# Two graph attention layers: layer 1's groups at the opening of a batch, and the turn of its first block at the end

## The edit

In an AB phase's first chunk the event list begins with a group of layer 1. Layer 0's maxima, exponentials, mean and first row values become events of that list (MAX, SUM, SPREAD, ROWS), with the second group behind them; the compares of these two groups stand between ScalarE's feature moves of blocks 2 and 3. The last block's parts (P, five instructions or pairs) and the scaling of layer 0's features (SCALE) stand among the first tiles. At a batch's end ScalarE normalizes two blocks of layer 1 right after it has moved layer 0's sums, and TensorE turns the first of them (T) ahead of the last two groups; y gets memory of its own for that. In the first chunk VectorE compares groups 6 and 10 in place of 0 and 1. The rows of layer 0 are spread through accA in place of accB.

```diff
+    OPENING_GROUPS = [6, 10]
...
-            if not last:
+            turn = [("T",)] if do_a and c == NC - 1 else []
+            if do_a and c == 0 and h < 3:
+                if h == 0:
+                    events += [g[0], ("MAX",), ("BITS", 0, 1), ("SUM",), ("SPREAD",), g[1], a[0], a[1], ("P", 0), a[2],
+                               ("SCALE", 1), ("ROWS",), g[2], ("P", 1), a[3], ("SCALE", 2), ("P", 2), ("A", G)]
+                    events += load + [("SCALE", 3), ("P", 3), ("A", G + 1), ("P", 4), g[3]] + eb
+                elif h == 1:
+                    events += [a[2], a[3], g[0], g[1], ("A", 2 * G)] + load + [g[2], g[3]] + eb
+                else:
+                    events += [a[1], a[2], g[0], g[1], a[3]] + load + [g[2], g[3]] + eb
+            elif not last:
                 events += [a[0], a[1], g[0], g[1]] + p1 + [a[2]] + load + p2 + [g[2], a[3]] + p3 + [g[3]] + eb
             else:
-                events += [a[0], a[1], a[2], a[3]] + ea + [g[0], g[1]] + load
+                events += [a[0], a[1], a[2], a[3]] + ea + [g[0], g[1]] + load + turn
                 events += [g[2], g[3]] + x1 + eb
...
-        vec = {"A": [], "AB": AB_GROUPS, "B": B_GROUPS}[kind]
+        vec = {"A": [], "AB": AB_GROUPS if c else OPENING_GROUPS, "B": B_GROUPS}[kind]
...
-    STEP_A_END = [("X1", 0), ("X2", 0), ("X3", 0)]
+    STEP_A_END = [("T",), ("X1", 0), ("X2", 0), ("X3", 0)]
...
-        y = part(AT_C, 2 * CH * F * 4, fp32).rearrange("p (s k f) -> p s k f", s=2, k=CH)
...
+        y = sb("y", [P, 2, CH, F])
...
+                def move_feature(t, k):
+                    act.wait_ge(S["feat_done"], CH * (NC * layer_index(ph, 0) + t) + (k + 1))
+                    nc.scalar.activation(S0[:, CH * t + k, :], accA[:, 2 + k % 2, 0:E0], ACT.Copy)\
+                        .then_inc(S["feat_moved0"], 1)
+                    if both and t >= 2:
+                        compare(kind, ph, 0, t - 2, [k])
...
                 if kind != "A":
-                    move_yt(1, 0)
-
-                    wait(act, S["x1_ready"], NC * ph + 1)
-                    norm(ph, 1, 1)
                     for t in range(1, NC):
...
-                        upto = min(i + (LEAD - 1 if i < G else LEAD), HG - 1)
+                        upto = min(i + (LEAD - 1 if i < G or i == HG - G - 1 else LEAD), HG - 1)
+                        if opening:
+                            upto = {0: 1, 1: 3}.get(i, upto)
...
                         nc.scalar.activation(numA[:, :, :], accA[:, :, 0:F + 1], ACT.Copy)\
                             .then_inc(S["a_moved"], 1)
-                    elif e == ("X1", 0) and c == NC - 1:
-
-
-                        if kind != "A":
-                            act.wait_ge(S["n_ready"], HG * (n - NC) + (NR + HG))
-                        norm(ph + 1, 1, 0)
+                        if c == NC - 1:
+                            norm(ph + 1, 1, 0)
+                            norm(ph + 1, 1, 1)
+                    elif e[0] == "T":
+                        move_yt(ph + 1, 1, 0)
...
+                    elif e[0] == "MAX":
+                        turn_max(kind, ph, 0)
+                    elif e[0] == "SUM":
+                        mean(kind, ph, 0)
+                    elif e[0] == "SPREAD":
+                        spread_rows(ph)
+                    elif e[0] == "ROWS":
+                        turn_rows(kind, ph, 0)
+                    elif e[0] == "T":
+                        pe.wait_ge(S["a_moved"], n + 2)
+                        turn_y(ph + 1, 1, 0)
```

More of the change, by code:

```diff
@@ L70, in order, with compared, vector_order @@
             eb = [("EB", h)] if do_b else []
-            if not last:
+            turn = [("T",)] if do_a and c == NC - 1 else []
[9 more added lines that the diff above has]
+            elif not last:
                 events += [a[0], a[1], g[0], g[1]] + p1 + [a[2]] + load + p2 + [g[2], a[3]] + p3 + [g[3]] + eb
             else:
-                events += [a[0], a[1], a[2], a[3]] + ea + [g[0], g[1]] + load
+                events += [a[0], a[1], a[2], a[3]] + ea + [g[0], g[1]] + load + turn
                 events += [g[2], g[3]] + x1 + eb
         return [e for e in events if e]
-    def compared(kind):
-        vec = {"A": [], "AB": AB_GROUPS, "B": B_GROUPS}[kind]
+    def compared(kind, c=1):
+        vec = {"A": [], "AB": AB_GROUPS if c else OPENING_GROUPS, "B": B_GROUPS}[kind]
         return vec, [i for i in range(HG) if i not in vec]
-    def vector_order(kind, events):
-        work = [e for e in events if e[0] in ("A", "G", "X1", "X2", "X3")]
-        own = compared(kind)[0]
+    def vector_order(kind, events, c):
+        work = [e for e in events if e[0] in ("A", "G", "X1", "X2", "X3", "MAX", "BITS", "SUM", "P")]
+        own = compared(kind, c)[0]
         out_order = []
@@ L94, in vector_order @@
                     out_order += [e]
-            elif e[0] in ("X1", "X2", "X3"):
+            elif e[0] not in ("G", "BITS"):
                 out_order += [e]
@@ L99, in vector_order @@
                 out_order += [("N", e[1], e[2]), ("S", e[1], e[2])]
-            if e[0] == "G" and e[1:] == (1, 0):
+            if e == ("G", 1, 0):
                 out_order += [("MEAN",)]
@@ L252, in compared_before @@
         def compared_before(kind, n, h):
-            own, theirs = [sum(i < G * h + G for i in part_) for part_ in compared(kind)[::-1]]
+            own, theirs = [sum(i < G * h + G for i in part_) for part_ in compared(kind, n % NC)[::-1]]
             before = compares_before(kind, n)
@@ L516, in norm @@
                         .then_inc(S["y_ready"], 1)
-            def features(kind, ph):
[L519 to L556, removed]
@@ new lines, in move_yt, with exps @@
+            def move_yt(ph, L, t):
+                f, s = NC * layer_index(ph, L) + t, t % 2
+                act.wait_ge(S["yt_turned"], f + 1)
+                wait(act, S["feat_done"], CH * (f - 1))
+                for k in range(KC):
+                    nc.scalar.activation(yT[:, s, k, :], accA[:, k, :], ACT.Copy,
+                                         accum_out=ysum[:, L, k, t:t + 1]).then_inc(S["yt_ready"], 1)
+            def exps(ph, L):
+                i = layer_index(ph, L)
+                act.wait_ge(S["chain"], 4 * i + 4)
+                if L == 0:
+                    nc.scalar.activation(v[0][:, :, :], dd[0][:, :, :], ACT.Exp, scale=LEAKY)\
+                        .then_inc(S["exp_ready"], 1)
+                else:
+                    nc.scalar.activation(v[1][:, :, :], dd[1][:, :, :], ACT.Exp, scale=LEAKY)
+                    nc.scalar.activation(wv[:, :, :], dd[1][:, :, :], ACT.Exp).then_inc(S["exp_ready"], 1)
+                    act.wait_ge(S["x2_ready"], H * NC * (ph - 1) + 1)
+                nc.scalar.activation(w[L][:, :, :], dd[L][:, :, :], ACT.Exp, scale=1 - LEAKY)
+                units = slice(H, H + 1) if L == 0 else slice(0, H)
+                nc.scalar.activation(R[:, units, :].rearrange("p u j -> p j u"), ss[L][:, :, :], ACT.Exp,
+                                     scale=-(1 - LEAKY)).then_inc(S["exp_ready"], 1)
+                act.wait_ge(S["exp_ready"], 2 * i + 2)
@@ new lines, in first_rows, with scale_features @@
+            def first_rows(ph):
+                act.wait_ge(S["rb_spread"], ph + 1)
+                nc.scalar.activation(Rb[:, H, :], accA[:, 0, :], ACT.Copy).then_inc(S["rb_made"], 1)
+            def scale_features(t):
+                for j in range(CH * t, CH * t + CH):
+                    nc.scalar.activation(S0[:, j, 0:F], S0[:, j, 0:F], ACT.Copy, scale=v[0][:, j, :])
+                js = slice(CH * t, CH * t + CH)
+                nc.scalar.activation(S0[:, js, F:F + 1], v[0][:, js, :], ACT.Copy).then_inc(S["hv_ready"], 1)
@@ L558, in features @@
+            def features(kind, ph):
+                both = kind == "AB"
+                def move_feature(t, k):
[4 more added lines that the diff above has]
+                        compare(kind, ph, 0, t - 2, [k])
                 if kind != "A":
-                    move_yt(1, 0)
@@ L561, in features @@
-                    wait(act, S["x1_ready"], NC * ph + 1)
-                    norm(ph, 1, 1)
                     for t in range(1, NC):
-                        move_yt(1, t)
+                        move_yt(ph, 1, t)
                         if t + 1 < NC:
                             norm(ph, 1, t + 1)
-                        elif kind == "AB":
+                        elif both:
                             norm(ph, 0, 0)
@@ L571, in features @@
                 if kind == "B":
-                    exps(1)
+                    exps(ph, 1)
                     move_rows(kind, ph, 1)
                     return
-                both = kind == "AB"
-                move_yt(0, 0)
+                move_yt(ph, 0, 0)
                 norm(ph, 0, 1)
                 if both:
-                    exps(1)
+                    exps(ph, 1)
                 for t in range(NC):
                     if t + 1 < NC:
```

(242 more changed lines are left out.)

82 lines of the change are left out of this document (5 added, 77 removed).

## What the kernel has to compute

```python
# layer 0
h = jnp.maximum(_layernorm(x, axis=-1), 0.0)
h = einsum('bnf,of->bno', h, W)
e = leaky_relu((h @ a_src)[:, :, None] + (h @ a_dst)[:, None, :], 0.2)
alpha = softmax(where(adj == 0, -1e9, e), axis=-1)
x = x + einsum('bij,bjo->bio', alpha, h)
# layer 1
h = jnp.maximum(_layernorm(x, axis=-1), 0.0)
f = (einsum('bni,oi->bno', h, W) + b).reshape(B, N, 4, 64)
logits = leaky_relu(s_src[:, :, None, :] + s_dst[:, None, :, :], 0.2)   # per head, from f
probs = softmax(where(adj[..., None] == 1, logits, -9e15), axis=2)
x = x + einsum('bijh,bjhc->bihc', probs, f).reshape(B, N, 256)
```

## Where the time went without the edit

| | |
|---|---|
| time, median of 3 runs | 2476.73 us (2473.46 to 2477.2) |
| profiled execution | 2473.74 us, span 2472.0 us |
| TensorE (PE) busy | 2242.0 us (91%) |
| VectorE (DVE) busy | 1941.4 us (79%) |
| ScalarE (ACT) busy | 1570.3 us (64%) |
| GpSimd (POOL) busy | 971.0 us (39%) |
| mean granted clock of TensorE | 0.972 of full speed |

### Its profile

One profiled execution on the slowest core, in us unless ns is written; L12 is line 12 of the kernel. 1 busy time (PEld: TensorE's weight loads), 2 busy tenths in 40 slices (PEclk: granted clock), 3 DMA queues, 4 the chain that ended last, 5 costly groups with the idle time before them and its releaser, 6 DMA issues. The chain is left out here.

```text
span 2472.0 us, 55957 instructions
## 1 busy us (share of the span) xinstructions
PE 2242.0 (91%) x22198; PEld 1997.5 (81%) x22198; DVE 1941.4 (79%) x3342; ACT 1570.3 (64%) x3162; POOL 971.0 (39%) x1293
## 2 busy tenths in 40 slices
PE   4998999989999899999999899998999989995776
PEld 3776988868887788878898698886888778884765
DVE  1558788788886888877888778878888688886997
ACT  4106666776665866667667666677666586664674
POOL 2111344514544154432544244451454415441466
PEclk9998999999999999999999899999999999998899
DMA  7761254324443144431443224442444314300110
GB/s 130 91 76 23 35 83 78 59 44 75 75 67 50 36 74 76 64 61 31 74 74 55 58 36 82 83 59 39 76 74 66 52 36 66 57 19 26 32 36 23
DMA packets 196580, 145.12 MB, mean 59 GB/s; under 512 B 142944, under 2 KB 144096, under 8 KB 196320
## 3 DMA queue, kind: packets, MB, share of 16 engines
q1 hardware_dynamic: 177888, 107.98, 18.3%
q0 software_dynamic: 18432, 33.56, 16.1%
HBM read 191.50 MB, written 50.66 MB: 98 GB/s over the span
## 5 line engine op out<-in xcount | busy, mean ns | idle before, releaser
L613 ACT ACTIVATE shared<-Rb,w 128x512 int8<-128x512 f32 x1728 | 1080.0, 721 | 333.2 <-DVE shared L1084 327.7
L802 PE MATMUL accA<-S,shared 128*128 128x257 f32 x4096 | 968.9, 389 | 37.0 <-DVE shared L1012 33.4
L802 PEld LDWEIGHTS accA<-S,shared 128*128 128x128 f32 x4096 | 768.0, 193 | 140.6 <-DVE shared L1012 40.9
L820 PE MATMUL accB<-Sw,shared 128*128 128x130 f16 x7680 | 749.0, 220 | 49.5 <-DVE shared L1088 45.4
L826 PE MATMUL accB<-Sv,shared 128*128 128x130 f16 x7680 | 749.4, 220 | 0.0
L1012 DVE SCALAR_TENSOR_TENSOR shared<-Rb,w,mask 128x512 f32<-128x512 f32 x512 | 446.1, 885 | 253.3 <-PE accA L802 239.2
L820 PEld LDWEIGHTS accB<-Sw,shared 128*128 128x128 fp8e4 x7680 | 521.1, 98 | 106.6 <-issue 75.0
L446 POOL TENSOR_TENSOR shared<-shared 128x520 f32<-128x520 f32 x128 | 165.3, 1291 | 953.3 <-ACT shared L658 940.4
L826 PEld LDWEIGHTS accB<-Sv,shared 128*128 128x128 fp8e4 x7680 | 514.6, 98 | 0.0
L1088 DVE TENSOR_TENSOR shared<-shared,mask 128x512 uint32<-128x512 uint32 x512 | 416.7, 814 | 10.4
L1084 DVE TENSOR_TENSOR shared<-shared,mask 128x512 uint32<-128x512 uint32 x432 | 324.6, 751 | 60.6 <-ACT shared L613 54.3
(11 more groups left out here) (97 smaller groups left out, 1669.0 us busy)
## 6 DMA issues: line engine op xcount, KB each, us to landing
Rb<-R_dram SPq DMA_DIRECT2D x152, 256.0 KB, 3.3
adj_bytes<-in_adj POOLq DMA_DIRECT2D x128, 256.0 KB, 5.3
xb<-in_x SPq DMA_DIRECT2D x32, 512.0 KB, 3.9
out<-xb SPq DMA_DIRECT2D x32, 512.0 KB, 2.8
mask<-adj_bytes SPq DMA_TRANSPOSE x128, 4.4
shared<-in_W SPq DMA_DIRECT2D x2, 256.0 KB, 3.0
R_dram<-R_rows SPq DMA_DIRECT2D x8, 32.0 KB, 1.8
a_cols<-in_a SPq DMA_DIRECT2D x8, 0.2 KB, 10.7
```

The lines of the kernel that those rows point to most:

```text
L613: last = nc.scalar.activation(cmp[:, slot, jj // 2, of_pair(jj % 2, 0, CI)], Rb[:, h, :], ACT.Sign, bias=w[1][:, JG * g + jj, h:h + 1], sc ...
L802: last = nc.tensor.matmul(accA[:, k, 0:F + 1], tiles[:, j % RING, k * P:(k + 1) * P], S0[:, j, 0:F + 1], start=j == 0, stop=j == NJ - 1)
L820: nc.tensor.matmul(acc[:, bank, col:col + NP], bits[:, g % BRING, 1, jj // 2, of_pair(jj % 2, k * P, P)], Sw[:, j, h, :, :].rearrange("p a ...
```

## Expected

The prediction took TensorE as full inside a batch and dry where a batch opens. From 2477 us it took 30 (openings) and 5 (clock) and added 3 (batch's end), predicting 2445 us, range 2422 to 2470.

## On the chip

New time over old: 1.0243, so slower.

The kernel with the change takes 2537.41 us (median of 4 runs, 2535.8 to 2539.91) against 2476.97 us before: a ratio of 1.0243, with a 95% interval of 1.023 to 1.0256. It is 60 us slower, where 32 us less were forecast.

A forecast was written before the change was run, and what follows sets the result against it.

The forecast's parts named there:

- the last group's compare comes late 7 times, at the batches' ends, and its bits are then 2 to 3 us late: At a batch's end ScalarE normalizes two blocks before comparing the last group; bits may be 2 to 3 us late, 7 times.
- the 17 us gained there: At the batch's end TensorE's wait of 2.17 us for the second block goes, 8 times, 17 us.
- 3 us in its sum: Batch's end: the second block's wait gone against the late last group, counted as even, less a few us: +3 in the sum.
- the wait of 2.17 us for the second block goes, and the late group takes about as much: At the batch's end, 17 us gained over 8 times and bits 2 to 3 us late 7 times count as about even.
- An opening gains 4.3 us: Where a batch opens, two groups (3.6 us) fill part of TensorE's gap: 4.3 us gained an opening, 30 us in all.
- The eight compares among the feature moves cost time: Compares between ScalarE's feature moves cost about 0.63 us each, where a move leaves 0.49 us free; part of the gap stays.
- The wait for rows from memory, feared at 3 us a batch: Strongest contrary case: compares among feature moves wait 3 us a batch for late rows; with a late last group, about 2480 us.
- The clock gives back 5 us: The tiles' first 16 instructions took 6.59 us at reduced clock; some of 2.7 us returns in a few batches, say 5 us.

## Review

### Why the prediction was wrong

**The main cause.** In every chunk, the change lets ScalarE's compares run three groups ahead, not four, at the last group before the fourth head. The compare of the chunk's last group then stands behind the move of layer 0's sums, which waits for the chunk's last tile. ScalarE walks its list in order, and so does VectorE, which needs that compare for its next bit operation: it stood idle for 7.64 us at the end of a batch's first chunk, 6.85 us in the second and third and 10.78 us in the last, while it could have worked ahead. The kernel before with this line alone took 2545.93 us, and 2477.22 without it. The whole change without the line took 2406.13 us, with it 2537.41: the line costs 131 us there, and the rest of the change gains 71 us. No run parts these 71 us further.

The section "Tensor Engine Instruction (MATMUL, LD_WEIGHTS)" of the page Perfetto Trace Analysis of the Trainium skill says that ScalarE and VectorE work their instructions off strictly in the order of their queue. The trace agrees: ScalarE idled 4.49 us ahead of the move, and the compare came behind it, though its rows were there and VectorE had given its buffer free at 585.43 us of the span, before that wait began.

**The step that failed: the last group's compare comes late 7 times, at the batches' ends, and its bits are then 2 to 3 us late.** The prediction saw the late compare, but only in the last chunk of a batch, where the normalizations are, and set it against the 17 us gained there: the two together are 3 us in its sum. The line has no condition on the chunk, and the move of the sums alone is enough. At each of the 21 boundaries (three between the four chunks of each of seven batches), for which the sum has no term, TensorE's waits went from one of 1.1 to 1.35 us to at least 4.13 us (in one batch 1.72 for bits, 1.41 for a tile, 1.00 for bits). With the line kept out of the first three chunks the kernel took 2459.19 us, 78 us less than the whole change; kept out of the last chunks too, it took another 53 us less, where the prediction had 14 to 21 us (7 times 2 to 3).

**Late for whom.** The prediction asked when the last group's bits would reach TensorE. At the boundaries they came in time: VectorE's second operation on them began at 596.04 us of the span, and no wait of TensorE above 0.3 us stands there. The loss came one chunk later. VectorE stood 7.64 us where it had stood 1.03 us before, so it began the next chunk's work (tiles, the compares of two groups, the end of layer 0's row block) with 6.6 us less lead, and TensorE waited for it 10 us on.

**The batch's end: the wait of 2.17 us for the second block goes, and the late group takes about as much.** In a steady batch (the sixth of the eight) the wait of 2.17 us went, and 2.73 us for the last group and 5.09 us for VectorE's first feature moves came: 5.6 us worse, not even. VectorE stood 10.78 us behind a compare that itself stood behind the move (1.03 us) and two normalizations (4.03 us), so layer 0's last rows and their statistics were late, and the feature moves queue behind those. With the compare back ahead of the move, 1.5 to 1.7 us of waits for the feature moves were left there in place of the 2.17, so the early turn by itself saves little of TensorE's waiting.

**An opening gains 4.3 us.** This held. TensorE's waits at an opening fell from 6.55 us (0.69 + 0.47 + 1.60 + 3.79) to 1.6 us in the sixth batch and 3.6 us in the third, a gain of 3 to 5 us. The order that the prediction worked out, with the maxima behind the first group and VectorE waiting with them, is what the timeline shows (VectorE waits 1.13 to 2.06 us for them in the seven batches).

**The eight compares among the feature moves cost time.** They cost next to nothing: with a compare of about 0.74 us behind each move, the moves still came every 0.88 us, as they did without (0.87). The prediction added durations that overlap at their ends: a move of 0.39 us is followed by the compare 0.27 us after its start. The wait for rows from memory, feared at 3 us a batch, was small: in five of the seven batches the first of these compares waits 0.26 to 0.62 us for them, in the other two not at all.

**The clock gives back 5 us.** The mechanism is there, but what it is worth hangs on the late compare. Before, the granted clock fell from 1.00 in the windows at a batch's start (0.68 in one 5 us stretch) and at its opening (0.60), after TensorE had waited; of its two levels that is a mix of 1.2 and 2.4 GHz. Summed over 5 us windows, (1 - clock) x length is 5.2 to 6.8 us in each of the seven batches. With the change it is 1.7 to 5.2 us, since the dip at the opening is gone but a new one follows the 5 us wait at the batch's start (0.55). With the compare put back ahead of the move it is 0 in the last four of them. Over the whole run it is 69 us before, 56 us after and 31 us with the compare put back. That sum also counts low clock while TensorE stood idle; its busy time, for the same instructions, is 2242.0, 2239.9 and 2208.8 us. By that, the change as it was made got 2 us back from the clock, and with the compare put back 33 us, about half of the 71 us that the rest of the change is worth.

The section "HAM oscillation — how this bites in real kernels" of the page TensorE: Matmul & The Clock Gate of the Trainium skill says that a stall between stretches of matmuls can make each stretch start at half the clock. The rows agree: at an opening before the change, waits of 0.69, 0.48, 1.60 and 3.79 us, with short instructions between them, were followed by 16 instructions of the tiles in 6.59 us, where such a row takes 3.69 us at a granted clock of 1.00 (at 550.51 us of the same trace).

**The account of a steady batch** (the sixth, from one start of features to the next): 293.6 us before, 303.6 after. The opening is 5.0 us better, the three boundaries 9.1 us worse (12.75 us of waits against 3.69), the batch's end 5.6 us worse: together 9.7 of the 10.0 us.

### What to carry to other kernels

When a change shortens how far one engine runs ahead, ask at every place where the rule applies which wait now stands in front of the work that slipped, and who idles behind it; a condition that is meant for the last pass and written for all passes is paid in all of them. An engine with spare time on average (VectorE, 79% busy) still sets the pace when its lead is taken away ahead of a stretch in which it has more to do than usual: the wait then shows on another engine, 10 us later and under another name. And where TensorE's idle gaps are closed, count the stretches of low clock behind them as well as the gaps.

### What the runs showed of the hardware that was not expected

The clock gave as much as the waits. With the change but the last group's compare put back ahead of the move (2406.13 us), TensorE's busy time was 2208.8 us for the same 22198 instructions, against 2242.0 us before, and its idle time 197 us against 230 us. In the fifth to the eighth batch no 5 us window was below 0.99 of the full clock. In the middle of the features waits of 0.90 and 1.33 us stand in that kernel as they do in the one before, where the clock fell around them in all seven batches (to 0.66 to 0.81 of full speed in the lowest 5 us window of each). The same waits thus go with either clock; what makes the difference, no run here tells.
